# The inverse softmax sums of an eight-core attention kernel: from 4-byte pieces to 1 KB pieces on their way through DRAM

## The chip, the cores and the metric

The kernel runs on all eight cores of one Trainium2 chip. Each core takes four of the 32 images and works alone; nothing is exchanged between cores. The metric is the device time of the slowest core, in microseconds (us). The profile shows one execution on its slowest core, here core 4. A core has five engines with instruction streams of their own: TensorE (PE, with its weight loads as PEld), VectorE (DVE), ScalarE (ACT), GpSimd (POOL) and SyncE (SP), which here issues every DMA of the program. Sixteen DMA engines move the data.

## What is computed

Two attention blocks follow each other on images of 128 channels and 1024 tokens (32 x 32). Each block, cut to what matters:

```python
x_norm = group_norm(x, gamma, beta)              # 32 groups in block 0, 8 in block 1
q, k, v = (x_r @ W.T + b for W, b in ...)        # x_r: 1024 tokens x 128 channels
sim  = einsum('bnc,bmc->bnm', q, k) * 128 ** -0.5
attn = softmax(sim, axis=-1)                     # 1024 x 1024 for each image
out  = einsum('bnm,bmc->bnc', attn, v) @ Wo.T + bo
return x + out
```

All is float32. Precision is kept by splitting each operand of the big products into a high and a low part, so each product is three matmuls.

## The kernel before

**Steps.** Four images through two blocks make eight attention passes, numbered b = 0 to 7. The program is software-pipelined in steps a = 1 to 8. Step a makes scores and exponentials of pass a, tile by tile (eight tiles of 128 queries, one to a *slot*, slots 0 to 7), while the probabilities of pass a-1 are turned (keys onto the partitions, where queries were) and multiplied with the values. The order is written out by hand for each engine; nothing is scheduled by a planner. Each engine works through its own list and stops at semaphores.

**Softmax.** `maxima` (VectorE, L1270) adds the row term and finds each row's maximum; `exponentials` (ScalarE, L811) makes exp and its row sum. Nothing is divided then. When all eight tiles of a pass are done, `reciprocals(a-1)` (VectorE, L1281) makes 128 x 8 inverse sums at the start of step a. The products accumulate in `ps_out` as channels x queries, 512 queries (a half) at a time, so the division has to be by column: `scaled_output` (VectorE, L1318) multiplies the half by `scale`, a 128 x 1024 tile that holds all 1024 inverse sums on every partition. `scaled_output(0, a-1)` stands in slot 5 of step a, `scaled_output(1, a-2)` in slot 1 (step 1: slots 3 and 7); the first product of the next half waits for it, since there is one `ps_out`.

**How the inverse sums get onto every partition.** They go through DRAM. `write_inverses` (SyncE, L517) stores `inv_sum` transposed, so that one query is one 4-byte element; `spread_inverses` (SyncE, L525) reads the 4 KB back to all 128 partitions.

**Moved tiles.** From pass 1 on, the first four tiles of each pass are not turned by TensorE but by DMA: GpSimd separates the 16-bit halves of the probabilities (`halve`, L620), SyncE writes them to DRAM (`write_halves`, L499; 512 KB a tile, the fourth in two parts), and transposing DMAs bring them back (`fetch_transposed`, L510). The DMA of a tile is one issue; the fourth tile is fetched in two. In the next step ScalarE takes the turned tiles in quarters (`high_moved`, L788 and L793): quarter 0 waits for the first parts of all four tiles, quarter 2 for the last part.

**SyncE's order.** All this stands in one list: for each step, `write_inverses`, the first tile's write, `spread_inverses`, the second tile's write, then fetches and writes in turn, and the wait of each blocks what stands behind it. In steps 6 and 7 a finished image is stored in between (L492).

**Halving a tile.** `halve(a, 0)` on GpSimd stands behind the group statistics of the next image, and these wait for `scattered_terms` in slot 1 of VectorE's list.

## Time and profile before

| | |
|---|---|
| Median of two runs | 374.38 us (373.77 to 374.99) |
| The profiled execution | 373.61 us |
| Its span, core 4, first to last instruction | 371.9 us |
| Spans of the other cores | 367.4 to 370.9 us |
| Busy of the span: PE, DVE, ACT, POOL | 75%, 60%, 52%, 34% |
| Mean granted TensorE clock, core 4 | 0.890 of full |
| DMA queue of SyncE, share of 16 engines | 68.5% |

The span is the core's own; 1.7 us of the execution lie around it. No engine is busy all the time: the kernel is bound by waits between engines and the DMA queue, and the rows below are about these. A row `A <- B` in the view of waits says that A's engine sat idle until B finished; "issue" as a releaser means that the profile names nothing.

### The profile page before, as it was taken

The numbers are of one execution on the slowest core, as the hardware profiler recorded it, in microseconds if no ns is written. First come the engines' busy times: TensorE is split into PE (matmuls) and PEld (weight loads), VectorE is DVE, ScalarE is ACT, GpSimd is POOL, SyncE is SP. The second block draws the span as 40 slices with busy tenths as digits, with TensorE's granted clock in tenths as the row PEclk, the third lists the DMA queues.
The fourth block names the chain that finished last, engine by engine and source line by source line (L and its number), as shares of the span: only waits on it lengthen the run. The fifth ranks groups of instructions, "written<-read, shape, count | busy, mean of one in ns | idle before, by whom it ended". The sixth has DMA issues, their size and how long they took to land.

```text
span 371.9 us, 3949 instructions; the slowest of 8 cores (367.4 to 371.9 us)
## 1 busy us (share of the span) xinstructions
PE 277.3 (75%) x1305; PEld 224.1 (60%) x1305; DVE 222.4 (60%) x405; ACT 193.9 (52%) x312; POOL 127.0 (34%) x141
## 2 busy tenths in 40 slices
PE   7999816979549955987949765997849693847535
PEld 7888615857438734765738644786638572735433
DVE  2999314779537963676738773687636681523342
ACT  1497311679615774476725765387715682322400
POOL 3453404276710537015641347116620260102000
PEclk9999955999959998799889999699869998796958
DMA  7205859915699195977599295977799496990040
GB/s 179 104 3 19 9 85 191 197 13 26 41 232 199 12 38 150 209 114 25 33 231 184 38 34 125 242 110 23 41 245 208 53 37 123 224 182 0 0 141 28
DMA packets 76948, 38.57 MB, mean 104 GB/s; under 512 B 67840, under 2 KB 71936, under 8 KB 76928
## 3 DMA queue, kind: packets, MB, share of 16 engines
q1 hardware_dynamic: 76928, 38.32, 68.5%
q8 instruction: 10, 0.16, 0.3%
q14 instruction: 10, 0.08, 0.2%
HBM read 6.82 MB, written 16.81 MB: 64 GB/s over the span
## 4 chain that ended last, share of the span: by engine, by line
DMA 44%; SPq 17%; PE 16%; issue 13%; DVE 6%; POOL 3%; ACT 2%; POOLq 0%; ACTq 0%; DVEq 0%
DMA planes<-halves 20%; DMA inverses<-inv_sum 16%; SPq L510 15%; DMA probs<-planes 6%; DMA scale<-inverses 3%; PE ps_out L905 2%; DVE ps_scores L1270 2%; PE ps_out L906 2%; PE ps_scores L878 2%; PE ps_out L907 2%; POOL halves L620 2%; DVE scaled L1318 1%; SPq L499 1%; PE ps_scores L989 1%; PE ps_scores L990 1%
## 5 line engine op out<-in xcount | busy, mean ns | idle before, releaser
L905 PE MATMUL ps_out<-probs_t_high,v_high 128*128 128x512 f32 x124 | 58.8, 474 | 75.9 <-DVE scaled L1318 66.4
L811 ACT ACTIVATE probs<-ps_scores,neg_max 128x1024 f32<-128x1024 f32 x62 | 69.2, 1115 | 62.9 <-DVE neg_max L1270 62.5
L1270 DVE CUSTOM_DVE_ANT_0 ps_scores<-ps_scores,row_term 128x1024 f32<-128x1024 f32 x62 | 76.0, 1226 | 21.4 <-PE ps_scores L992 20.8
L905 PEld LDWEIGHTS ps_out<-probs_t_high,v_high 128*128 128x128 f32 x124 | 25.9, 209 | 87.4 <-DVE scaled L1318 70.7
L620 POOL COPY halves<-probs 128x2048 uint16<-128x2048 uint16 (+1 forms) x35 | 53.5, 1551 | 41.3 <-ACT probs L811 38.1
L778 ACT ACTIVATE probs_t_high<-ps_trans 128x512 fp32r<-128x512 f32 x66 | 36.2, 596 | 50.3 <-PE ps_trans L1011 44.1
L907 PE MATMUL ps_out<-probs_t_high,v_low 128*128 128x512 f32 x124 | 53.9, 435 | 0.0
L906 PE MATMUL ps_out<-probs_t_low,v_high 128*128 128x512 f32 x124 | 53.8, 434 | 0.0
L989 PE MATMUL ps_scores<-hn_s_high,g_high 128*128 128x512 f32 x122 | 53.5, 439 | 0.0
L990 PE MATMUL ps_scores<-hn_s_low,g_high 128*128 128x512 f32 x122 | 51.3, 421 | 0.0
L1318 DVE TENSOR_TENSOR scaled<-ps_out,scale 128x512 f32<-128x512 f32 x16 | 11.0, 687 | 65.2 <-issue 45.5
L1288 DVE TENSOR_TENSOR probs_t_low<-ps_trans,probs_t_high 128x512 fp32r<-128x512 f32 x66 | 42.6, 684 | 8.0 <-ACT probs_t_high L778 7.9
L642 POOL TENSOR_TENSOR image<-scaled,image 128x512 f32<-128x512 f32 x14 | 19.0, 1359 | 74.0 <-DVE scaled L1318 74.0
L1011 PE MATMUL ps_trans<-identity,probs 128*128 128x128 f32 x264 | 36.0, 280 | 8.9 <-DVE probs_t_low L1296 6.0
L1011 PEld LDWEIGHTS ps_trans<-identity,probs 128*128 128x128 f32 x264 | 31.7, 146 | 16.4 <-issue 9.0
L788 ACT ACTIVATE probs_t_high<-probs 128x1024 fp32r<-128x1024 f32 x27 | 28.4, 1057 | 23.4 <-DMA probs<-planes 21.0
L992 PE MATMUL ps_scores<-hn_s_high,g_low 128*128 128x512 f32 x122 | 40.0, 411 | 0.0
L1296 DVE TENSOR_TENSOR probs_t_low<-ps_trans,probs_t_high 128x1024 fp32r<-128x1024 f32 x24 | 29.2, 1216 | 17.8 <-ACT ps_trans L793 17.7
L907 PEld LDWEIGHTS ps_out<-probs_t_high,v_low 128*128 128x128 f32 x124 | 26.4, 213 | 6.6
L906 PEld LDWEIGHTS ps_out<-probs_t_low,v_high 128*128 128x128 f32 x124 | 26.6, 214 | 3.9
L989 PEld LDWEIGHTS ps_scores<-hn_s_high,g_high 128*128 128x128 f32 x122 | 25.6, 209 | 5.1
L990 PEld LDWEIGHTS ps_scores<-hn_s_low,g_high 128*128 128x128 f32 x122 | 25.2, 207 | 5.1
(158 smaller groups left out, 363.9 us busy)
## 6 DMA issues: line engine op xcount, KB each, us to landing
planes<-halves SPq DMA_DIRECT2D x21, 512.0 KB, 7.7
scale<-inverses SPq DMA_DIRECT2D x8, 512.0 KB, 6.5
planes<-halves SPq DMA_DIRECT2D x14, 256.0 KB, 4.6
image<-in_x SPq DMA_DIRECT2D x3, 512.0 KB, 7.1
out<-image SPq DMA_DIRECT2D x3, 512.0 KB, 6.2
probs<-planes SPq DMA_TRANSPOSE x35, 6.9
image<-in_x SPq DMA_DIRECT2D x2, 256.0 KB, 3.4
w_raw<-in_weights SPq DMA_DIRECT2D x4, 128.0 KB, 5.3
```

The source lines that it names most:

```text
L510: sp.dma_start_transpose(probs[b % 2][:, tile, keys].bitcast(U16).rearrange("p (k q) -> p k q", q=2 * P), planes[n].rearrange("p h k -> (p ...
L620: pool.tensor_copy(halves[n % PLANES][:, :, keys], probs[b % 2][:, tile, keys].bitcast(U16) .rearrange("p (k h) -> p h k", h=2)).then_inc( ...
L811: act.activation(probs[parity][:, tile, :], scores_banks(a, tile)[:, :], ACT.Exp, scale=-1.0, bias=neg_max[parity][:, tile:tile + 1], accu ...
L905: pe.matmul(ps, stationary[HIGH], moving[HIGH], start=start, stop=False)
L906: pe.matmul(ps, stationary[HIGH], moving[LOW], start=False, stop=False)
L907: return pe.matmul(ps, stationary[LOW], moving[HIGH], start=False, stop=stop)
L989: pe.matmul(ps, queries[HIGH], hn_split[parity][HIGH][:, keys], start=True, stop=False)
L990: pe.matmul(ps, queries[HIGH], hn_split[parity][LOW][:, keys], start=False, stop=False)
L992: mm = pe.matmul(ps, queries[LOW], hn_split[parity][HIGH][:, keys], start=False, stop=True)
L1011: mm = pe.transpose(trans_banks(b, quarter)[:, at:at + P], probs[b % 2][:, 4 * half + j, key:key + P], identity[:, :])
L1270: dve.tensor_tensor_reduce(out=banks[:, :], in0=banks[:, :], in1=row_term[parity][:, tile:tile + 1].broadcast_to([P, N]), scale=-1.0, scal ...
L1288: dve.tensor_tensor(low_part[:, part], trans_banks(b, quarter)[:, part], high_part[:, part].bitcast(F32), ALU.subtract).then_inc(trans_emp ...
```

## The change

The inverse sums still go through DRAM, but in another form. After `reciprocals`, VectorE runs one more instruction, `inverse_rows`: the 128 x 8 inverse sums are read with each element repeated 32 times (128 x 8 x 32) and put through its transpose of 32 x 32 blocks. In the result every partition holds the 256 inverse sums of its own block of 32 partitions, in 1 KB. `write_inverses` stores these 128 rows of 1 KB, so that DRAM holds 32 equal rows of 4 KB (in the order block, tile, query); `spread_inverses` reads the 32 rows four times, so that each partition gets one row of 4 KB. As the order within a row is now another, `scaled_output` reads and writes with one more level in its access patterns (tile, block, query).

The wait for the earlier write to DRAM moves from `reciprocals` to `inverse_rows`, and in SyncE's list `spread_inverses` moves ahead of the first tile's write.

```diff
-        inverses = nc.dram_tensor("inverses", [STEPS, TILES, P], F32, kind="Internal").ap()
+        inverses = nc.dram_tensor("inverses", [STEPS, BLOCK, N], F32, kind="Internal").ap()
+        inv_rows = [sb(f"inv_rows{i}", [P, TILES * BLOCK]) for i in (0, 1)]
...
+        def by_block(buffer):
+            return buffer.rearrange("p (t r q) -> p t r q", r=P // BLOCK, q=BLOCK)
...
             def write_inverses(b):
-                sp.wait_ge(inv_sum_ready, b + 1)
-                sp.dma_start(inverses[b].rearrange("t p -> p t"), inv_sum[b % 2][:, :],
-                             allow_slow_non_contiguous=True) \
+                sp.wait_ge(inv_rows_ready, b + 1)
+                sp.dma_start(inverses[b].rearrange("j (r c) -> r j c", c=TILES * BLOCK), inv_rows[b % 2][:, :]) \
                     .then_inc(inverses_written[b % 2], 16)
             def spread_inverses(b):
                 sp.wait_ge(inverses_written[b % 2], 16 * (b // 2 + 1))
                 wait(sp, out_scaled, 2 * (b - 1))
-                sp.dma_start(scale[b % 2][:, :],
-                             inverses[b:b + 1].rearrange("b t p -> b (t p)").broadcast_to([P, N])) \
+                sp.dma_start(scale[b % 2][:, :], inverses[b:b + 1].broadcast_to([P // BLOCK, BLOCK, N])) \
                     .then_inc(scale_loaded[b % 2], 16)
             for b in range(MOVED_FROM, STEPS):
                 write_inverses(b - 1)
+                spread_inverses(b - 1)
                 write_halves(b, 0)
-                spread_inverses(b - 1)
                 write_halves(b, 1)
...
                 dve.wait_ge(exp_done, TILES * (b + 1))
-                if b > 1:
-                    dve.wait_ge(inverses_written[b % 2], 16 * (b // 2))
                 dve.reciprocal(inv_sum[b % 2][:, :], row_sum[b % 2][:, :]).then_inc(inv_sum_ready, 1)
+            def inverse_rows(b):
+                dve.wait_ge(inv_sum_ready, b + 1)
+                wait(dve, inverses_written[b % 2], 16 * (b // 2))
+                dve.transpose(inv_rows[b % 2][:, :].rearrange("p (t q) -> p t q", q=BLOCK),
+                              inv_sum[b % 2][:, :].rearrange("p (t q) -> p t q", q=1).broadcast_to([P, TILES, BLOCK])) \
+                    .then_inc(inv_rows_ready, 1)
...
                 wait(dve, out_done, 2 * (b - 1) + half + 1)
-                part = slice(half * HALF, (half + 1) * HALF)
-                dve.tensor_tensor(scaled[half][:, :], ps_out[:, :], scale[b % 2][:, part], ALU.mult) \
+                tiles = slice(half * TILES // 2, (half + 1) * TILES // 2)
+                dve.tensor_tensor(by_block(scaled[half][:, :]), by_block(ps_out[:, :]),
+                                  scale[b % 2][:, :].rearrange("p (r t q) -> p t r q", r=P // BLOCK, t=TILES)[:, tiles],
+                                  ALU.mult) \
                     .then_inc(out_scaled, 1)
```

The low parts were made by VectorE before and still are, but for most of those of the normalised image, which GpSimd makes in both kernels; the diff does not touch them.

How it moves instructions, at two places. SyncE's list from the end of step 1 into step 2; `inverses`, `scale`, `planes` are the targets named above. Before:

```order
L510 DMA_TRANSPOSE probs<-planes 128x4x256 [waits last_part_written]
L517 DMA inverses<-inv_sum 128x8x1 [waits inv_sum_ready]
L499 DMA planes<-halves 128x2048 [waits halves_ready]
L525 DMA scale<-inverses 128x1024 [waits inverses_written1]
L499 DMA planes<-halves 128x2048 [waits halves_ready]
L510 DMA_TRANSPOSE probs<-planes 128x8x256 [waits halves_written0]
```

The same place with the change:

```order
L516 DMA_TRANSPOSE probs<-planes 128x4x256 [waits last_part_written]
L523 DMA inverses<-inv_rows 4x32x256 [waits inv_rows_ready]
L531 DMA scale<-inverses 128x1x1024 [waits inverses_written1]
L505 DMA planes<-halves 128x2048 [waits halves_ready] x2
L516 DMA_TRANSPOSE probs<-planes 128x8x256 [waits halves_written0]
```

The read back of the inverse sums, and with it the wait for their write, now stands ahead of the first tile's write. The write's shape in DRAM has an outermost dimension of 4, where it had 128.

VectorE's list at the start of step 2, before:

```order
L1165 TENSOR_REDUCE group_sum<-gathered 128x8
L1281 RECIPROCAL inv_sum<-row_sum 128x8
L1233 TENSOR_SCALAR row_term<-ps_front,r_bias 128x3
L1242 TENSOR_TENSOR v_low<-ps_front,v_high 128x384
L1270 ISA ps_scores,neg_max<-ps_scores,row_term 128x1024
```

And with the change:

```order
L1170 TENSOR_REDUCE group_sum<-gathered 128x8
L1284 RECIPROCAL inv_sum<-row_sum 128x8
L1291 STREAM_TRANSPOSE inv_rows<-inv_sum 128x256
L1238 TENSOR_SCALAR row_term<-ps_front,r_bias 128x3
L1247 TENSOR_TENSOR v_low<-ps_front,v_high 128x384
L1275 ISA ps_scores,neg_max<-ps_scores,row_term 128x1024
```

One instruction is added, ahead of the first maximum of the step (the row `ISA`); nothing else on VectorE changes its place.

## Rows read from the trace of the kernel before

**Rows 1.** the page: engine busy us (share of the span) xinstructions.

```profile
PE 277.3 (75%) x1305; PEld 224.1 (60%) x1305; DVE 222.4 (60%) x405; ACT 193.9 (52%) x312; POOL 127.0 (34%) x141
```

**Rows 2.** waits: who waited for whom, us in total, times, longest.

```profile
DVE scaled L1318 <- issue: 45.5, 6, 10.3
...
DVE scaled L1318 <- DMA scale<-inverses: 15.9, 2, 10.3
```

**Rows 3.** waits of SyncE's queue, same columns.

```profile
SPq L525 <- DMA inverses<-inv_sum: 102.4, 8, 20.4
```

**Rows 4.** timeline, VectorE: start us, us, engine, line, work [idle before <-releaser].

```profile
58.41 0.69 DVE L1318 TENSOR_TENSOR scaled<-ps_out,scale 128x512 f32<-128x512 f32 x1 [10.32 <-DMA scale<-inverses]
...
79.87 0.20 DVE L1281 RECIPROCAL inv_sum<-row_sum 128x8 f32<-128x8 f32 x1 [0.71 <-ACT probs L811]
...
106.29 0.69 DVE L1318 TENSOR_TENSOR scaled<-ps_out,scale 128x512 f32<-128x512 f32 x1 [8.08 <-issue]
...
112.56 1.23 DVE L1270 CUSTOM_DVE_ANT_0 ps_scores<-ps_scores,row_term 128x1024 f32<-128x1024 f32 x1 [2.64 <-PE ps_scores L992]
...
120.00 0.19 DVE L1281 RECIPROCAL inv_sum<-row_sum 128x8 f32<-128x8 f32 x1
...
358.34 0.69 DVE L1318 TENSOR_TENSOR scaled<-ps_out,scale 128x512 f32<-128x512 f32 x1 [10.32 <-issue]
```

**Rows 5.** timeline, SyncE's queue: three issues of step 3, one of step 7.

```profile
129.23 0.34 SPq L499 DMA_DIRECT2D planes<-halves  x1
141.45 0.33 SPq L525 DMA_DIRECT2D scale<-inverses  x1
...
144.63 3.82 SPq L510 DMA_TRANSPOSE probs<-planes  x1
...
312.76 4.42 SPq L510 DMA_TRANSPOSE probs<-planes  x1
```

**Rows 6.** chain of waits in order of time: start us, us, what.

```profile
32.08 17.94 DMA inverses<-inv_sum
...
161.01 1.30 SPq L510
...
330.32 12.88 DMA probs<-planes
...
359.88 0.43 PE ps_out L906
...
365.86 0.23 PE ps_out L906
```

**Rows 7.** timeline, ScalarE: the first copy of moved data, steps 3, 4, 8.

```profile
120.88 1.06 ACT L788 ACTIVATE probs_t_high<-probs 128x1024 fp32r<-128x1024 f32 x1 [0.44 <-DMA probs<-planes]
...
163.43 1.06 ACT L788 ACTIVATE probs_t_high<-probs 128x1024 fp32r<-128x1024 f32 x1 [1.93 <-DMA probs<-planes]
...
334.20 2.00 ACT L788 ACTIVATE probs_t_high<-probs 128x1024 fp32r<-128x1024 f32 x2 [5.94 <-DMA probs<-planes]
```

**Rows 8.** groups by line: xcount | busy us, mean ns | idle before.

```profile
L1296 DVE TENSOR_TENSOR probs_t_low<-ps_trans,probs_t_high 128x1024 fp32r<-128x1024 f32 x24 | 29.2, 1216 | 17.8 <-ACT ps_trans L793 17.7
...
L1300 DVE TENSOR_TENSOR probs_t_low<-probs,probs_t_high 128x1024 fp32r<-128x1024 f32 x3 | 3.7, 1221 | 6.9 <-ACT probs_t_high L788 6.9
...
L1162 DVE STREAM_TRANSPOSE gathered<-gather 128x64 f32<-128x64 f32 x6 | 1.5, 245 | 0.2
```

**Rows 9.** DMA, all issues: the input vectors, 128 rows of 48 bytes.

```profile
column<-in_vectors SPq DMA_DIRECT2D x1, 6.0 KB, 3.9
```

**Rows 10.** DMA issues 107.4:108 and 50.3:51.5 us; last column, us to landing.

```profile
planes<-halves SPq DMA_DIRECT2D x1, 512.0 KB, 4.2
...
planes<-halves SPq DMA_DIRECT2D x1, 512.0 KB, 9.2
```

**Rows 11.** page, issues: count, KB each, median us to landing.

```profile
scale<-inverses SPq DMA_DIRECT2D x8, 512.0 KB, 6.5
```

**Rows 12.** windows: us, busy of PE PEld DVE ACT POOL, PEclk, DMA, GB/s.

```profile
276.00:278.00 2.00, 2.00 (x6) 1.56 (x5) 0.89 (x2) 0.99 (x2) 0.00 (x0) 0.50 1.15 334
```

More of the change, by code:

```diff
@@ L221, in two_blocks @@
         inv_sum_ready = sem("inv_sum_ready")
+        inv_rows_ready = sem("inv_rows_ready")
         inverses_written = [sem(f"inverses_written{i}") for i in (0, 1)]
@@ L1374, in opening @@
                 reciprocals(0)
+                inverse_rows(0)
                 statistics_of_half(2, two, 1)
@@ L1398, in step @@
                         reciprocals(a - 1)
+                        inverse_rows(a - 1)
                     if a == 1 and slot in (3, 7):
```

## The prediction, made before the changed kernel had run

> **What bounds the kernel now.** I read the page's busy shares first: TensorE, the busiest engine, is at work 75% of the span [rows 1], so the time lies in waits. The view of waits says which: `scaled_output` on VectorE stands still for 45.5 + 15.9 = 61.4 us in eight waits, one in each step [rows 2]. Two of the eight are put down to the read of the inverse sums, the six others to nothing, but they are the same instruction. The reader is to see in SyncE's own waits that this queue waits 102.4 us in eight times for the 4 KB write of the inverse sums [rows 3], and in the chain that the first of these writes takes 17.94 us [rows 6], with hardly anything else in flight.
>
> The write does harm twice. VectorE's timeline shows the first: it stops in slot 5 until `scale` is there, 10.32 us in step 1, 8.08 in step 2, 10.32 in step 8 [rows 4]. SyncE's timeline shows the second: in step 3 the first tile's write is issued at 129.23, but the queue stands at the write of the inverse sums until 141.45, and the first fetch comes only at 144.63, when the tile's write has landed, 15.4 us after its issue [rows 5], where a write of the same size, between two fetches, took 4.2 us [rows 10]. From that fetch on the queue is busy with fetches until 161.01 + 1.30 = 162.31 [rows 6], and ScalarE takes the first turned quarter at 163.43, after a wait for DMA [rows 7]. So there are two loops of equal length, VectorE's with its stop and the queue's. To win, both must get shorter, and the longer one decides.
>
> **Part 1: VectorE's stop.** Gone if `scale` lands before slot 5. The added transpose delivers 128 x 256; one of 128 x 64 took 245 ns, and 1024 elements took 1221 ns in another instruction, so about 1.02 ns an element [rows 8]: 0.25 + 192 x 1.02 ns = 0.45 us, and with its wait for the reciprocal 0.6. As 128 x 1024 operands in strided pieces took 1221 ns where plain ones took 1216 [rows 8], I cost the finer access patterns of `scaled_output` at nothing; their pieces are of 32 elements, shorter than those, and I bound them at 0.7 us more for each of 16 instructions, a second 128 x 512 pass.
>
> What the 1 KB write takes, no row shows. Below, it is the landing of 128 pieces of 48 bytes, 3.9 us [rows 9]; above, the 17.94 us of today. I take 5, near the lower end, since it has as many pieces as the vectors and an eighth of today's 1024. Read back in 6.5 us [rows 11], `scale` is there some 12 us after the reciprocals. Slot 5 comes 18 us after them (step 2: reciprocals at 79.87, stop from 106.29 - 8.08 = 98.21 on [rows 4]). So all 61.4 us of stops can go. TensorE, idle behind each stop, starts again at half clock: 0.43 us a matmul just after one, 0.23 later [rows 6]. VectorE therefore waits 2.64 us for scores in slot 6 [rows 4], half of which, 1.3 us, I put down to the clock.
>
> A step without a stop is then, from step 2, 18.34 us before it and 120.00 - 106.29 = 13.71 after it, less 1.3, plus 0.6: 31.35 us on the engines.
>
> **Part 2: the queue's loop.** Let H be the time at which ScalarE takes the first turned quarter. All that follows hangs on it: the exponentials of the next tile stand behind it on ScalarE, `halve` behind these, the tile's write behind that.
> - H to the issue of the first tile's write: 129.23 - 120.88 = 8.35 us in step 3 [rows 5, 7]. It stays.
> - Today, 15.4 us until it lands. With the inverse sums out of the way: 4.2 us at best, 9.2 with the read of the inverse sums just ahead of it [rows 10]. I take 6, nearer to the lower one: the queue is free at H - 1.1 [rows 6, 7] and issues the write of the inverse sums then, so the read leaves at about H + 4, over four us ahead of the tile.
> - First fetch to the next H: 163.43 - 144.63 = 18.80 us in step 3, and 334.20 - 312.76 = 21.44 in step 7, where an image is stored in between [rows 5, 7]. It stays; its fetches, writes and their landings are the same.
>
> The loop is 8.35 + 6 + 18.80 = 33.15 us in steps 2 to 5 and 35.79 in steps 6 and 7. It is longer than the engines' 31.35, so it decides: the stop's gain is not had in full.
>
> The queue is moved past, too: the first tile's write now waits for that of the inverse sums. This costs nothing while that one, issued at H - 1.1, lands within 9 us, by H + 8.35; behind the tile stand all fetches, so past that point each us is lost in every step.
>
> At this place a form of the transfers matters. The new write and read have an outermost dimension of 4 where the old ones had 128, as the order of the queue shows for the write. If a transfer is shared out by that dimension, four engines carry the 512 KB of the read, 131 KB each. The busiest stretch I found moved 334 GB/s on sixteen, 20.9 each [rows 12]: 6.3 us. In the write of 4.2 us each engine moved a sixteenth of 512 KB [rows 10]; at that rate a fourth takes 16.8. At 6.3 the sum stays as it is (the four are free at H + 10.3, the tile lands by H + 14.5, 6.1 after its issue). Halfway between the two, the four are free at H + 15.5, the tile lands at H + 19.7, 11.3 after its issue, and six steps grow by 5.3 each: 32 us. I cannot see from this trace how transfers are shared out, so I let the sum stand and keep this as a rival. The Trainium skill ("DMA: Bandwidth & Descriptors", the section on why a DMA increments its semaphore by 16) speaks for it: the engines used are the largest number up to 16 that divides the slowest dimension of both sides, here 4 for write and read, where the old ones have 16.
>
> **Part 3: both ends.** Step 1 to the second reciprocals: 79.87 less the stop of 10.32 and 1.3 of clock, plus 0.6 [rows 4]: 68.85. The queue's loop is not yet closed there. After the last H: today 371.9 - 334.20 = 37.7 us [rows 7]. In it the last fetched part lands 12.88 us after the last fetch, at 343.20 [rows 6], because today's write is in flight beside it; without it, the part is there when it is wanted. That saves 7 us of ScalarE's wait, but TensorE is at work at half clock for some 4 of them, so I take 3. The stop of 10.32 goes [rows 4]. That leaves 24 us; 20 if all 7 count, 27 if neither the 3 does.
>
> **The sum.** 68.85 + 4 x 33.15 + 2 x 35.79 + 24 = 297.0 us of span, against 371.9. The execution was 1.7 us longer than its span, 373.6; and the median is 0.8 above it, 374.4. So 297.0 + 1.7 + 0.8 = 299.5. I say 299. The tile's landing alone moves it from 289 (4.2 us) to 319 (9.2).
>
> **The rivals.**
> - A, *the engines decide.* The fetches run faster once no 4-byte pieces and no late read are among them, and the loop falls below 31.35: 68.85 + 6 x 31.35 + 24 + 2.5 = 283. For it: in step 3 the window from fetch to H holds the read and the second tile's write, both of which now come earlier. Against it: SyncE is busy issuing nearly all through it. 18%.
> - B, *four engines.* As above, the tile's write stands behind the read on the four engines that carry it: 299 + 32 = 331. For it, the shapes; against it, that the range of rates reaches down to where nothing is lost. 15%.
> - C, *the write lands in 9 to 16 us.* Something but the number of pieces holds it up, say to 13: the tile's issue moves from H + 8.35 to H + 12.3, 299 + 6 x 3.9 = 322. 7%.
> - D, *slower.* The write still takes some 20 us, as the longest of SyncE's waits does today (20.4 [rows 3]): it is a matter of its landing in DRAM, not of its pieces. Then the stops stay, and the tile's write, ahead of the read before, is behind it. Its issue is at H - 1.1 + 20.4 + 0.4 = H + 19.7, the first fetch 9.2 later at H + 28.9, today at 144.63 - 120.88 = H + 23.75: 5.15 a step, six steps, 374 + 31 = 405. It decides from a landing of about 15 us on (H - 1.1 + 15.2 + 0.4 + 9.2 = H + 23.7). Against it: larger transfers land in 4.2 us. 5%. Just about that point lies *no change*, 3%: the stops half gone, the fetches no earlier.
>
> **How the numbers follow.** The forecast, both loops shortened and the queue's deciding, has 52%. The range 282 to 328 holds it with the bounds of the tile's landing, A but for its edge, most of C and somewhat under half of B; D, no change and the rest of B are out. 2%, about what a measurement of this kernel can tell from no change, is 7.5 us. Faster by more: 52 + 18 + 15 + 7 = 92%; within 3%; slower 5%.
>
> **What would show it.** Right: `inverse_rows` near 0.45 us; the write's landing near 5 us; no wait at `scaled_output` above 1 us in slot 5; the first fetch 14 to 15 us after ScalarE's first copy; steps of 33 us; SyncE's wait at the read's line down from 102 us to under 40; TensorE busy over 85%. A: ScalarE's waits for moved data gone and TensorE near 95%. B: the read's landing over 10 us. C and D: SyncE's wait there is still above 70 us. The prediction is wrong above all if the first tile's write lands later than 9 us after its issue, or if the chain of waits runs through some third loop, say GpSimd's `halve`, which I took as fixed.

## The result, and the profile after

The changed kernel takes 281.94 us (median of 11 runs), the kernel before 374.9 us (10 runs beside them). The ratio is 0.751, with a 95% interval of 0.746 to 0.756: 25% faster. I forecast 299 us with a range of 282 to 328; the measured time lies at its lower edge, just outside. The profiled execution took 281.95 us, its span on the slowest core is 280.2 us. In some executions the cores of one half of the chip show a lower clock and the time is some per cent longer (292.21 and 296.18 us among the 11 here); a ratio is taken from the others alone, a median of times from all, so the two can move apart.

The page of the changed kernel, its engines (busy us and share of the span), TensorE's granted clock in 40 slices, and the lines of the chain that ended last:

```profile
PE 253.1 (90%) x1305; PEld 208.3 (74%) x1305; DVE 225.4 (80%) x413; ACT 192.9 (69%) x312; POOL 127.0 (45%) x141
...
PEclk9999999999999999999999999999999999998699
...
SPq L516 15%; DVE ps_scores L1275 8%; DMA probs<-planes 6%; DMA planes<-halves 4%; DMA scale<-inverses 4%; PE ps_out L910 4%; PE ps_trans L1016 4%; PE ps_out L911 3%; PE ps_out L912 3%; ACT probs L816 3%; PE ps_scores L883 3%; DVE probs_t_low L1308 3%; POOL halves L625 2%; PE ps_scores L994 2%; PE ps_scores L995 2%
```

TensorE is now at work 90% of the span where it was 75% [rows 1], and its clock stays at the upper level but for the end: the mean granted clock of this core is 0.988 of full, where it was 0.890. The write of the inverse sums, 16% of the chain before, is gone from its first places.

The waits (who waited for whom, us in total, times, longest), to be held against [rows 2]:

```profile
ACT probs_t_high L793 <- DMA probs<-planes: 7.0, 4, 2.5
...
DVE scaled L1330 <- PE ps_out L912: 4.1, 2, 2.6
...
DVE scaled L1330 <- DMA scale<-inverses: 2.8, 1, 2.8
```

VectorE's eight stops of 61.4 us are one of 2.8, in step 1. The 4.1 us behind products are at the end, where nothing else is left. SyncE's own waits, against [rows 3]:

```profile
SPq L523 <- DVE inv_rows L1291: 39.3, 6, 27.7
SPq L505 <- POOL halves L625: 38.7, 15, 5.4
SPq L516 <- DMA planes<-halves: 30.7, 7, 9.1
SPq L531 <- DMA inverses<-inv_rows: 22.8, 8, 3.3
```

The queue waited 102.4 us for the write of the inverse sums; it waits 22.8 now (L531). Of the rest, it mostly waits for work to be there: for the transposed sums (L523, 27.7 us of it at the start of the program) and for halved tiles (L505).

VectorE's timeline (start us, us, engine, line, work), against [rows 4]:

```profile
32.71 0.45 DVE L1291 STREAM_TRANSPOSE inv_rows<-inv_sum 128x256 f32<-128x256 f32 x1
...
47.61 0.69 DVE L1330 TENSOR_TENSOR scaled<-ps_out,scale 128x512 f32<-128x512 f32 x1 [2.82 <-DMA scale<-inverses]
...
66.45 0.20 DVE L1284 RECIPROCAL inv_sum<-row_sum 128x8 f32<-128x8 f32 x1 [0.71 <-ACT probs L816]
...
97.15 0.19 DVE L1284 RECIPROCAL inv_sum<-row_sum 128x8 f32<-128x8 f32 x1
...
140.53 1.83 DVE L1212 SCALAR_TENSOR_TENSOR shift<-scattered,gain,column 128x1 f32<-128x1 f32 x1
```

The added transpose takes 0.45 us. Steps are from one reciprocal to the next: 97.15 - 66.45 = 30.7 us, then 32.1; the four that follow are 30.8, 32.3, 30.6 and 30.3, where they were 40 to 43. Last, SyncE's timeline in steps 1 and 4 (as [rows 5]) and ScalarE's first copies of moved data in steps 3, 4, 5 and 8 (as [rows 7]):

```profile
33.19 0.68 SPq L523 DMA_DIRECT2D inverses<-inv_rows  x1
36.65 0.56 SPq L531 DMA_DIRECT2D scale<-inverses  x1
37.25 2.34 SPq L505 DMA_DIRECT2D planes<-halves  x2
48.71 1.98 SPq L516 DMA_TRANSPOSE probs<-planes  x1
...
138.21 2.17 SPq L505 DMA_DIRECT2D planes<-halves  x2
144.42 3.16 SPq L516 DMA_TRANSPOSE probs<-planes  x1
```

```profile
98.97 1.06 ACT L793 ACTIVATE probs_t_high<-probs 128x1024 fp32r<-128x1024 f32 x1 [1.36 <-DMA probs<-planes]
...
129.55 1.05 ACT L793 ACTIVATE probs_t_high<-probs 128x1024 fp32r<-128x1024 f32 x1
...
162.09 1.06 ACT L793 ACTIVATE probs_t_high<-probs 128x1024 fp32r<-128x1024 f32 x1 [1.57 <-DMA probs<-planes]
...
255.70 2.00 ACT L793 ACTIVATE probs_t_high<-probs 128x1024 fp32r<-128x1024 f32 x2 [2.51 <-DMA probs<-planes]
```

The 1 KB write is through in 36.65 - 33.19 = 3.5 us. In step 4 the first tile's write leaves at 138.21 and the first fetch at 144.42. In step 1 the tile's write stands right behind the read and the first fetch comes only 48.71 - 37.25 = 11.5 us later; the read, issued at 36.65, ends VectorE's stop at 47.61, after 11 us. ScalarE waits for moved data at the start of step 3 (1.36 us at 98.97), not of step 4 (129.55), again of step 5 (1.57 at 162.09), then of steps 7 and 8. Two loops of nearly equal length can look so.

### The profile page after: what moved, and what is told of

It is laid out like the page before. It is cut to its first block, busy times and chain, and to the rows that moved or that the text cites. A ratio compares the mean times of both kernels' runs of the same rounds, so it can differ in the third digit from the quotient of the medians.

```text
span 280.2 us, 3957 instructions; the slowest of 8 cores (274.0 to 280.2 us)
## 1 busy us (share of the span) xinstructions
PE 253.1 (90%) x1305; PEld 208.3 (74%) x1305; DVE 225.4 (80%) x413; ACT 192.9 (69%) x312; POOL 127.0 (45%) x141
## 4 chain that ended last, share of the span: by engine, by line
PE 30%; SPq 17%; DVE 17%; DMA 16%; issue 10%; ACT 6%; POOL 3%; DVEq 0%; ACTq 0%; POOLq 0%
SPq L516 15%; DVE ps_scores L1275 8%; DMA probs<-planes 6%; DMA planes<-halves 4%; DMA scale<-inverses 4%; PE ps_out L910 4%; PE ps_trans L1016 4%; PE ps_out L911 3%; PE ps_out L912 3%; ACT probs L816 3%; PE ps_scores L883 3%; DVE probs_t_low L1308 3%; POOL halves L625 2%; PE ps_scores L994 2%; PE ps_scores L995 2%
## 5 line engine op out<-in xcount | busy, mean ns | idle before, releaser
L625 POOL COPY halves<-probs 128x2048 uint16<-128x2048 uint16 (+1 forms) x35 | 53.5, 1551 | 31.4 <-ACT probs L816 31.4
L910 PE MATMUL ps_out<-probs_t_high,v_high 128*128 128x512 f32 x124 | 53.5, 432 | 9.8 <-DVE scaled L1330 9.7
L994 PE MATMUL ps_scores<-hn_s_high,g_high 128*128 128x512 f32 x122 | 49.9, 409 | 0.0
L911 PE MATMUL ps_out<-probs_t_low,v_high 128*128 128x512 f32 x124 | 49.3, 398 | 0.0
L912 PE MATMUL ps_out<-probs_t_high,v_low 128*128 128x512 f32 x124 | 49.3, 397 | 0.0
L995 PE MATMUL ps_scores<-hn_s_low,g_high 128*128 128x512 f32 x122 | 48.0, 393 | 0.0
L1016 PEld LDWEIGHTS ps_trans<-identity,probs 128*128 128x128 f32 x264 | 30.2, 140 | 15.7 <-issue 10.6
L997 PE MATMUL ps_scores<-hn_s_high,g_low 128*128 128x512 f32 x122 | 37.8, 391 | 0.0
L910 PEld LDWEIGHTS ps_out<-probs_t_high,v_high 128*128 128x128 f32 x124 | 23.7, 191 | 18.2 <-DVE scaled L1330 11.6
L793 ACT ACTIVATE probs_t_high<-probs 128x1024 fp32r<-128x1024 f32 x27 | 28.4, 1057 | 10.1 <-DMA probs<-planes 7.0
L912 PEld LDWEIGHTS ps_out<-probs_t_high,v_low 128*128 128x128 f32 x124 | 23.7, 191 | 5.7
L997 PEld LDWEIGHTS ps_scores<-hn_s_high,g_low 128*128 128x128 f32 x122 | 22.9, 188 | 5.3
L911 PEld LDWEIGHTS ps_out<-probs_t_low,v_high 128*128 128x128 f32 x124 | 23.9, 193 | 3.4
L994 PEld LDWEIGHTS ps_scores<-hn_s_high,g_high 128*128 128x128 f32 x122 | 23.0, 188 | 4.1
```

The lines of the kernel that those rows point to most:

```text
L625: pool.tensor_copy(halves[n % PLANES][:, :, keys], probs[b % 2][:, tile, keys].bitcast(U16) .rearrange("p (k h) -> p h k", h=2)).then_inc( ...
L910: pe.matmul(ps, stationary[HIGH], moving[HIGH], start=start, stop=False)
L911: pe.matmul(ps, stationary[HIGH], moving[LOW], start=False, stop=False)
L912: return pe.matmul(ps, stationary[LOW], moving[HIGH], start=False, stop=stop)
L994: pe.matmul(ps, queries[HIGH], hn_split[parity][HIGH][:, keys], start=True, stop=False)
L995: pe.matmul(ps, queries[HIGH], hn_split[parity][LOW][:, keys], start=False, stop=False)
```

## The experiments

The runs were made in four groups, each on one chip and beside the kernel before, whose median was 374.6 to 383.9 us in the four. The changed kernel itself had a ratio of 0.751 in the group of the result and 0.731 in another, so only a comparison within a group is sharp; one across groups is called so. H is, as in the prediction, the time of ScalarE's first copy of moved data in a step.

### One part of the change undone at a time

**The order alone undone.**

```diff
                 write_inverses(b - 1)
-                spread_inverses(b - 1)
                 write_halves(b, 0)
+                spread_inverses(b - 1)
```

> The changed kernel (282 us) with one part undone: in SyncE's list the read of the inverse sums stands behind the first tile's write again, as before the change. Theory 1 (the form of the write is what counts, but the place of the read matters since it now takes about 11 us to land, as step 1 of the changed kernel shows): the read leaves about 5 us later, at H + 9, lands at H + 20, two us after slot 5, so scaled_output stops some 2 us in steps 2 to 7: 288 to 295 us. Rival (the read needs the 6.5 us it needed before): it lands at H + 15.5, no stop, and the first tile's write is ahead of the read: 280 to 283 us.

Measured: 294.1 us, ratio 0.766 (0.761 to 0.772). Its waits, the same three groups as above:

```profile
ACT probs_t_high L793 <- DMA probs<-planes: 14.6, 6, 4.9
...
DVE scaled L1330 <- issue: 4.3, 5, 1.3
...
DVE scaled L1330 <- DMA scale<-inverses: 3.2, 1, 3.2
```

The size is theory 1's (the changed kernel is not in this group; the ratio lies above both that it had), the mechanism only half. VectorE's stops are 1.3 us at most in steps 2 to 6 and 3.2 in step 1, less than I had. What grew is ScalarE's wait for moved data, from 7.0 to 14.6 us: the read, slow as it is, now lies beside the second tile's write and the fetches, and from the first fetch to the next H it is 20.5 to 23.6 us (17 to 18 in the changed kernel), although the first fetch comes 3 us after the tile's write. The issue of this fetch alone keeps SyncE busy for 8.0 to 9.2 us, against 2.0 to 3.2 in the changed kernel.

**The form alone undone.** The kernel before, with the order of the change.

```diff
                 write_inverses(b - 1)
+                spread_inverses(b - 1)
                 write_halves(b, 0)
-                spread_inverses(b - 1)
```

> The kernel before (374 us) with one part of the change: the read of the inverse sums stands ahead of the first tile's write, while the write keeps its 1024 pieces of 4 bytes. It prices rival D of the prediction. Theory 1 (the write stays at 18 to 21 us, and now holds up the first tile's write and all fetches behind it): its issue at H + 19.7, the first fetch 5 to 9 us later, against H + 23.75 before: 1 to 5 us more in each of six steps, 380 to 405 us. Rival (the tile's write was held up in the DMA engines anyway, so that the order is nothing): 372 to 378 us.

Measured: 385.4 us beside 382.7 of the kernel before, ratio 1.005 (1.000 to 1.010). The absolute time is in theory 1's range only since the kernel before took 382.7 us on this chip; by the ratio the rival's number holds, and the order is worth nothing here. Its reason, that the tile's write was held up in any case, does not: the first fetch of steps 2 and 3 comes 26.8 and 26.6 us after H, where it came 22.5 and 23.8, as theory 1 had it; from step 4 on it comes 18.2 to 22.6 us after an H that is itself held up by the wait for data. Its waits:

```profile
ACT probs_t_high L788 <- DMA probs<-planes: 68.3, 7, 14.9
...
DVE scaled L1318 <- issue: 20.6, 4, 7.5
...
DVE scaled L1318 <- DMA scale<-inverses: 12.4, 1, 12.4
```

The stops fell from 61.4 to 33.0 us, and ScalarE's waits for moved data rose from 21.0 to 68.3: one wait has turned into the other. The issue of the first fetch, though, is short; in step 3 it keeps SyncE busy for 1.35 us where it was 3.82 [rows 5]:

```profile
151.18 1.35 SPq L510 DMA_TRANSPOSE probs<-planes  x1
```

Form and order together: 1.005 with the order alone, 0.766 with the form alone, 0.751 with both (0.731 in another group).

### What the transfers take by themselves

> The disputed transfers by themselves: behind the end of the changed kernel SyncE issues nine forms, three times each, waiting for each before the next. In order: (1) 1024 pieces of 4 bytes, as the write before; (2) 128 pieces of 4 bytes; (3) 1024 pieces of 32 bytes; (4) 128 pieces of 32 bytes; (5) 128 pieces of 1 KB with an outermost dimension of 4, the write of the change; (6) the same 128 KB with an outermost dimension of 128; (7) 512 KB read from one row of 4 KB, as before; (8) 512 KB read with an outermost dimension of 4, the read of the change; (9) the same with 32. Theory 1 (the number of pieces sets the write's time, the outermost dimension the number of engines): forms 1 and 3 about 18 us, 2 and 4 some 2 us, 5 about 3.4 and 6 about 2.3, 7 and 9 some 5 us, 8 some 9 to 11. Rival for the write (the size of a piece sets it): 2 and 4 are slow too, and 3 is faster than 1. Rival for the read (equal or different rows matter, not the outermost dimension): 8 and 9 alike, 7 other. Its time is of no use beyond that.

Its code, in short (`small`, `table` and `rows` are DRAM tensors of 8 x 128, 128 x 8 x 32 and 32 x 1024 elements):

```diff
+            forms = [
+                lambda: sp.dma_start(small.rearrange("t p -> p t"), inv_sum[0][:, :], ...),
+                lambda: sp.dma_start(small[0:1].rearrange("t p -> p t"), inv_sum[0][:, 0:1], ...),
+                lambda: sp.dma_start(table[:, :, 0:TILES], eights(inv_rows[0][:, 0:TILES * TILES])),
+                lambda: sp.dma_start(table[:, 0, 0:TILES], inv_sum[0][:, :]),
+                lambda: sp.dma_start(rows.rearrange("j (r c) -> r j c", c=TILES * BLOCK), inv_rows[0][:, :]),
+                lambda: sp.dma_start(table.rearrange("p t q -> p (t q)"), inv_rows[0][:, :]),
+                lambda: sp.dma_start(scale[0][:, :], rows[0:1].broadcast_to([P, N])),
...
+            for i, form in enumerate([f for f in forms for _ in range(3)]):
+                form().then_inc(form_done, 16)
+                sp.wait_ge(form_done, 16 * (i + 1))
```

SyncE's timeline behind the end of the kernel, where an issue starts when the one before it has landed (L564 to L570 are forms 1 to 6, L571, L572 and L574 forms 7 to 9):

```profile
361.12 0.33 SPq L565 DMA_DIRECT2D small<-inv_sum  x1
...
368.63 0.32 SPq L565 DMA_DIRECT2D small<-inv_sum  x1
...
376.73 0.56 SPq L567 DMA_DIRECT2D table<-inv_rows  x1
...
379.21 0.54 SPq L567 DMA_DIRECT2D table<-inv_rows  x1
...
386.96 0.32 SPq L568 DMA_DIRECT2D table<-inv_sum  x1
...
388.40 0.57 SPq L569 DMA_DIRECT2D rows<-inv_rows  x1
...
391.77 0.55 SPq L569 DMA_DIRECT2D rows<-inv_rows  x1
...
415.81 0.56 SPq L572 DMA_DIRECT2D scale<-rows  x1
...
425.65 0.53 SPq L572 DMA_DIRECT2D scale<-rows  x1
...
447.79 0.54 SPq L574 DMA_DIRECT2D scale<-rows  x1
...
451.62 0.51 SPq L574 DMA_DIRECT2D scale<-rows  x1
```

From one issue to the next:

| Form | us |
|---|---|
| 1: 1024 pieces of 4 bytes | 18.0, 25.1, 16.7 |
| 2: 128 pieces of 4 bytes | 15.6, 7.5, 8.1 |
| 3: 1024 pieces of 32 bytes | 2.5, 2.4, 2.4 |
| 4: 128 pieces of 32 bytes | 1.4 |
| 5: 128 pieces of 1 KB, outermost dimension 4 | 3.4, 3.4, 3.3 |
| 6: the same, outermost dimension 128 | 1.8 |
| 7: 512 KB read from one row, 128 | 3.8, 3.8, 4.5 |
| 8: the same from 32 rows, outermost dimension 4 | 9.8, 9.2, 9.3 |
| 9: the same from 32 rows, outermost dimension 32 | 3.7, 3.8 |

The view of windows gives the busy share of the sixteen DMA engines meanwhile (the last but one number; the last is GB/s), in forms 1, 8 and 9:

```profile
304.50:328.00 23.50, 0.00 (x0) 0.00 (x0) 0.00 (x0) 0.00 (x0) 0.00 (x0) 0.50 0.02 0
...
416.80:424.80 8.00, 0.00 (x0) 0.00 (x0) 0.00 (x0) 0.00 (x0) 0.00 (x0) 0.50 0.24 65
...
448.50:451.50 3.00, 0.00 (x0) 0.00 (x0) 0.00 (x0) 0.00 (x0) 0.00 (x0) 0.50 0.51 175
```

For the write my theory 1 fell: it is not the number of pieces. 1024 pieces of 32 bytes land in 2.4 us, and 128 of 4 bytes need 7.5 to 15.6. The 4-byte pieces are slow, and the DMA engines are busy only 0.02 of that time, so they hardly move anything while the queue waits; whether the pieces are slow for their size alone, or because those of forms 1 and 2 lie next to each other in DRAM and come from different partitions, is open, since 4-byte pieces spaced apart were not tried. For the read and for the 128 KB theory 1 holds: 8 and 9 differ by their outermost dimension alone (4 or 32), and 9.2 us become 3.7; 5 and 6 likewise, 3.4 and 1.8. That is the rule of the Trainium skill which the prediction cites ("DMA: Bandwidth & Descriptors", on why a DMA increments its semaphore by 16), and these numbers agree with it. So does the busy share: 0.24 with form 8, where four engines of sixteen would be 0.25, and 0.51 with form 9.

### The read on sixteen engines

```diff
-                sp.dma_start(scale[b % 2][:, :], inverses[b:b + 1].broadcast_to([P // BLOCK, BLOCK, N])) \
+                sp.dma_start(scale[b % 2][:, :],
+                             inverses[b].rearrange("j (o c) -> j o c", o=1).broadcast_to([BLOCK, P // BLOCK, N])) \
```

> The changed kernel (282 us), with the read's shape turned: since all 32 rows in DRAM are equal, partition p reads row p // 4 and not p mod 32, so the outermost dimension of the source is 32 where it was 4; bytes, pieces and their size stay. Theory 1 (a transfer is shared out by its outermost dimension: four engines carried the read, sixteen do now): the read lands in 5 to 8 us instead of 11; the stop of 2.8 us in step 1 goes, and the first fetch of step 1 comes 3 to 5 us earlier; later steps gain little, since there the read is away before the tile's write: 277 to 281 us. Rival (the 11 us of step 1 come from the two tile writes issued right behind the read): still a stop of 2 to 3 us in step 1, 281 to 283 us.

Measured: 276.35 us, ratio 0.719 (0.710 to 0.727); again in the last group 274.8, ratio 0.732 (0.722 to 0.743). The changed kernel, in two other groups, had 281.9 us and 0.751, and 280.4 us and 0.731. The ratios across groups do not settle it, 0.732 against 0.731; the times, 276.4 and 274.8 against 281.9 and 280.4, stand apart, and so do the steps below. So it is some 2% faster, by a comparison across groups, and a little more than expected. SyncE's timeline in steps 1 and 5:

```profile
36.07 2.31 SPq L505 DMA_DIRECT2D planes<-halves  x2
42.10 1.96 SPq L516 DMA_TRANSPOSE probs<-planes  x1
...
164.88 2.17 SPq L505 DMA_DIRECT2D planes<-halves  x2
167.64 2.34 SPq L516 DMA_TRANSPOSE probs<-planes  x1
```

In step 5 the tile's write is through in 167.64 - 164.88 = 2.8 us, where the changed kernel takes 4.9 to 6.4; only in step 6 is it 4.4 here. I had said that later steps gain little there; they gain 3 us in the queue's loop. In step 1 the first fetch follows the tile's write after 42.10 - 36.07 = 6.0 us instead of 11.5, and the stop there is gone. ScalarE's waits for moved data are down to 3.4 us in two times, from 7.0 in four, and steps 2 to 6, from one reciprocal to the next, are 30.6 to 30.9.

### Which loop is the longer one

**The first tile's write earlier.** On GpSimd, `halve(a, 0)` is put ahead of `output(1, a - 2)` and `reciprocal_of_scattered(a + 1)`.

```diff
+                    halve(a, 0)
                     if a > 2:
...
-                    for tile in range(MOVED):
+                    for tile in range(1, MOVED):
                         halve(a, tile)
```

> The changed kernel (282 us), with GpSimd's list altered: the halving of the first tile stands ahead of the addition of the previous output and of the reciprocal root, so the first tile's write leaves about 3.3 us earlier (H + 5 instead of H + 8.35). Theory 1 (the queue's loop is 31.4 us and the engines' 30.7; ScalarE waits for moved data only in every second step): those waits go, 1.5 us in each of three or four steps: 276 to 279 us. Rival 1 (the queue's loop still decides, as the prediction had it): 6 x 3.3 us less, 262 to 266 us, or down to where the engines stop it. Rival 2 (the engines alone decide, and the later reciprocal root costs): 281 to 285 us.

Measured: 282.7 us, ratio 0.738 (0.732 to 0.744), in the group in which the read on sixteen engines had 0.719: no gain against the changed kernel's time in other groups. That is the range of rival 2, but not for its reason. The tile's write left at H + 5.1 to 5.5 instead of 8.4 to 8.7, but took 8.5 to 10.1 us to land instead of 4.9 to 6.4. All that was gained waited behind the read; in the last run below, with the same early halving and the read on sixteen engines, the write lands in 4.2 us.

**More work for VectorE.** In slot 6 of steps 2 to 7, one product of 128 x 512 into an unused buffer, on the kernel with the read on sixteen engines.

```diff
+                    if 1 < a < STEPS and slot == 6:
...
+                        dve.tensor_tensor(pad[:, :], still, still, ALU.mult) \
+                            .then_inc(pad_done, 1)
```

> The base with one more VectorE instruction in slot 6 of steps 2 to 7, a product of 128 x 512 into a buffer that nobody reads, 0.69 us by the rows of that size. It asks whether VectorE sets the engines' loop of 30.7 us. If it does: 6 x 0.69 = 4 us more. If TensorE does (busy 92% of the span): under 1.5 us more.

> The changed kernel with the read shared out over sixteen engines, unaltered, as the base of the two runs beside it on the same chip: 274 to 278 us, ratio 0.71 to 0.725.

Measured: ratio 0.734 (0.720 to 0.747) beside 0.732 of the base, some 0.5 us; the medians are 277.1 and 274.8 us. VectorE's timeline of the base, then with the added product, reciprocals of steps 3 and 4:

```profile
94.71 0.19 DVE L1285 RECIPROCAL inv_sum<-row_sum 128x8 f32<-128x8 f32 x1
...
125.66 0.20 DVE L1285 RECIPROCAL inv_sum<-row_sum 128x8 f32<-128x8 f32 x1
```

```profile
95.08 0.19 DVE L1287 RECIPROCAL inv_sum<-row_sum 128x8 f32<-128x8 f32 x1
...
117.96 1.07 DVE L1427 TENSOR_TENSOR pad<-w_raw 128x512 f32<-128x512 f32 x1
...
126.03 0.19 DVE L1287 RECIPROCAL inv_sum<-row_sum 128x8 f32<-128x8 f32 x1
```

The added instruction took 1.07 us here, and the step is 126.03 - 95.08 = 30.95 us, as in the base; the others from 2 to 6 differ by 0.03 us at most. VectorE does not set the step.

**More work for TensorE.** Three more matmuls of 128 x 512 in slot 6 of the same steps.

```diff
+                            if half == 0 and tile == 6 and a > 1:
+                                for _ in range(3):
+                                    pe.matmul(ps, queries[HIGH], hn_split[parity][HIGH][:, keys], start=True, stop=True)
```

> The base with three more matmuls of 128 x 512 in slot 6 of steps 2 to 7, copies of the first one of the tile's scores, whose result the next one overwrites; 0.23 us each in the chain of waits, 0.7 us a step. If TensorE sets the loop: 6 x 0.7 = 4 us more. If it has slack in that slot: under 1.5 us more.

Measured: 278.7 us, ratio 0.744 (0.736 to 0.752), 3.9 us above the base. Its reciprocals of steps 3 and 4:

```profile
99.30 0.19 DVE L1288 RECIPROCAL inv_sum<-row_sum 128x8 f32<-128x8 f32 x1
...
130.96 0.19 DVE L1288 RECIPROCAL inv_sum<-row_sum 128x8 f32<-128x8 f32 x1
```

The step is 31.66 us, 0.71 longer, and the other steps from 2 to 6 are 0.70 to 0.73 longer, as much as three matmuls at 0.23 us; only the last, from 7 to 8, is not. These five make 3.6 of the 3.9 us. (The profiled execution reached its second reciprocals 3.9 us late, in a step without added work; that is not part of this reading.) TensorE sets the engines' loop.

### The late read and the late second write

On the kernel with the read on sixteen engines:

```diff
                 write_inverses(b - 1)
-                spread_inverses(b - 1)
                 write_halves(b, 0)
+                sp.wait_ge(halves_written[moved_tile(b, 0) % PLANES], 16 * (moved_tile(b, 0) // PLANES + 1))
+                spread_inverses(b - 1)
```

> The changed kernel with the read of the inverse sums shared out over sixteen engines (276 us), but with the read and the second tile's write held back until the first tile's write has landed, as the 4-byte write held them back in the kernel before. It asks why the stretch from the first fetch to the next H fell from 18.8 and 21.4 us to 17.3. Theory 1 (it was the late read and the late second write, on which the second fetch waits): the stretch is 18.5 to 21 us again, ScalarE waits for moved data in most steps, 282 to 290 us. Rival (it was the DMA traffic of the 4-byte pieces themselves): the stretch stays under 17.5, 276 to 279 us.

Measured: 281.65 us, ratio 0.735 (0.730 to 0.740): between the ranges of theory 1 and the rival. From the first fetch to the next H it is 18.3 us in steps 2 to 5 and 20.2 and 20.3 in steps 6 and 7. But its base without the late read (in another group) has 19.5, 19.9 and 19.6 there: when the first fetch comes early, the stretch is filled with waiting for halved tiles or for the engines, so its length alone decides nothing. Taken from H to H, steps 2, 6 and 7 are 32.0, 34.8 and 31.4 us against 30.8, 32.9 and 29.5 of the base, the others within 0.3. So holding read and second write back costs 1.2 to 1.9 us in a step in which the queue's loop decides, and 4.7 us from H of step 2 to H of step 8. Of the 1.9 us in steps 6 and 7, 1.5 and 1.2 lie ahead of the first fetch, where the queue now has the read and the second write to issue.

What the two do inside the stretch is seen in the time for which the issues of fetches keep SyncE busy. The first fetch of step 3, with the read issued 1.2 us ahead of it:

```profile
107.23 0.58 SPq L531 DMA_DIRECT2D scale<-inverses  x1
...
108.46 5.12 SPq L516 DMA_TRANSPOSE probs<-planes  x1
```

The same from SyncE's timelines of the other runs, steps 2 to 7:

| Kernel | Issue of the first fetch, us | All five issues of a step, mean, us |
|---|---|---|
| Before: 4-byte write, read and second write late | 3.8 to 4.9 | 15.6 |
| The form alone undone: 4-byte write, new order | 1.4 to 2.8 | 12.9 |
| Changed; the same again | 2.0 to 3.2; 1.8 to 2.9 | 13.4; 13.3 |
| Read on sixteen engines; the same again | 2.3 to 3.4; 2.2 to 3.6 | 13.4; 14.2 |
| The same, read and second write held back | 4.7 to 5.8 | 15.2 |
| The order alone undone: late read on four engines | 8.0 to 9.0 | 18.1 |

The issues are short with either form of the write when the read and the second tile's write are away early, and long with either form when they leave just ahead of the first fetch. So it is the order that shortened them, and not the 4-byte pieces that were gone; that part of theory 1 holds.

### Two versions that beat both kernels

With the read on sixteen engines, `store(b - IMAGES - 2)` moved behind the last fetch of its step:

```diff
                 write_halves(b, 2)
-                if b >= IMAGES + 2:
-                    store(b - IMAGES - 2)
...
                 fetch_transposed(b, 3, 1)
+                if b >= IMAGES + 2:
+                    store(b - IMAGES - 2)
```

> The changed kernel with the read of the inverse sums shared out over sixteen engines (276 us), and the stores of images 0 and 1 in steps 6 and 7 moved behind the last fetch of the step. Theory 1 (with this read the queue's loop has slack in steps 2 to 5 and none in steps 6 and 7, where the store lies in it; ScalarE waits 1.9 and 1.5 us there): those waits go, 272 to 275 us. Rival (the waits come from something else in those steps): 275 to 278 us.

Measured: 275.0 us, at the meeting point of the two ranges, ratio 0.718 (0.714 to 0.722), in the same group as the changed kernel with 280.4 us and 0.731 (0.728 to 0.735):

> The changed kernel once more, unaltered, so that the runs of this call can be held against it on the same chip. Both theories: a ratio to the kernel before of 0.73 to 0.76, 280 to 285 us; ScalarE's waits for moved data in every second step.

The changed kernel's waits did not come in every second step this time: ScalarE waited 1.45, 0.17, 3.40 and 1.44 us at the start of steps 4, 6, 7 and 8. With the late stores these waits are gone, and the step from 7 to 8 is 28.97 us where its base had 30.7 and, in the later group, 30.2. What the late stores are worth against that base in the whole time, 275.0 us against 276.4 and 274.8 in other groups, is not shown. Then the halving first as well, by the edit shown above:

> As the run with the late stores, and the halving of the first tile ahead of the addition of the previous output and the reciprocal root on GpSimd, so that the first tile's write leaves 3.3 us earlier. Theory 1 (the engines' loop of 30.7 us decides now, and the queue's has slack): no more than 1 us against the run with the late stores, 271 to 275 us, every step 30.6 to 30.9 us. Rival (the queue's loop still decides somewhere): 268 to 271 us.

Measured: 272.7 us, ratio 0.712 (0.708 to 0.716). The median is 2.3 us lower, but the intervals of the ratios overlap, the steps are those of the run with the late stores to 0.02 us, and the spans 270.9 and 270.7; I read no further gain in it. Both are 2 to 3% faster than the changed kernel. The rest of the time is TensorE's: 93% of the span in the first of them.

## Why the prediction was wrong, point by point

- **What bounds the kernel: right.** One slow write made VectorE's stops and held up the queue; both went with its form.
- **Part 1, VectorE: right in the main.** 0.45 us forecast and measured for the transpose. The stops are gone but for 2.8 us in step 1, which I did not have: I took the read back at 6.5 us, and there it took 11. `scaled_output` takes 683 ns with the finer patterns, 687 before. The write lands in 3.4 to 4.0 us where I took 5. The reason I gave for it, the number of pieces, was wrong.
- **The engines' step: right,** 31.35 us forecast, 30.6 to 30.8 in steps 2, 4 and 6, in which nothing else decides. It is TensorE's loop, not VectorE's, as the two runs with added work show on the kernel with the read on sixteen engines.
- **Part 2, H to the tile's write: right,** 8.35 us forecast, 8.4 to 8.7 (7.2 in step 7).
- **Part 2, the tile's landing: right in size,** 6 forecast, 4.9 to 6.4 measured (mean 5.8). But the way was another, and that the 6 came out is in part luck: with the read on sixteen engines it is 2.7 us in five of six steps, below the 4.2 that I took as the best. I had kept that as rival B, at 331 us, from a landing of 11 us. The four engines were there; the read took 9.2 to 9.8 us by itself, in the lower part of my 6.3 to 16.8, but it left early enough to cost 3 us a step and not 5.3 on top of the 6. In step 1, where it does not leave early, the write took 11.5 us.
- **Part 2, first fetch to the next H: wrong, and this made the forecast wrong.** I wrote that it stays, 18.80 us in steps 2 to 5 and 21.44 in steps 6 and 7, 118.1 in all. Measured: 17.3, 17.4, 17.7, 16.7, 18.1 and 17.3, together 104.4. Those 13.7 us are most of the 16.8 by which the span was missed (297.0 against 280.2); from H of step 2 to H of step 8 I had 204.2 us, the trace has 255.70 - 66.69 = 189.0. 2.8 of them come from pricing six steps by two: the six stretches of the kernel before are 18.3, 18.8, 18.2, 17.6, 21.0 and 21.4, together 115.3. The other 10.9 are in the issues of the fetches, which I took as fixed: they kept SyncE busy for 15.6 us a step before and for 13.4 now, 13.1 us in six steps, a part of which shows as slack in the steps in which the engines decide. They are shorter since the read and the second tile's write no longer leave just ahead of the first fetch: held back again, 15.2 us; with the 4-byte write and the new order, 12.9. Rival A gave this as its reason, and the change itself had made it so. What of the DMA engines' load makes an issue long was not separated.
- **Part 3, both ends: right in the main.** The second reciprocals 68.85 forecast, 66.45 measured, 2.4 us less; after the last H 24 forecast, 280.2 - 255.70 = 24.5 measured.
- **The choice between the loops.** I let the queue's decide, by 1.8 us a step (33.15 against 31.35). From H to H the steps took 32.3, 30.6, 32.5, 30.6, 32.5 and 30.5 us, 31.5 in the mean, 0.8 above the engines' 30.7. That is near rival A, for the reason given there, at 283 us. But A had ScalarE's waits gone and TensorE near 95%, and 7.0 us of waits in four steps and 90% were measured; its number came out so well in part because its engines' step was 0.6 us too long, which is luck. It had 18%, and the range ended on it, at 282, as if a loop priced from one step of the trace had no error below.
- **D, slower: right that it did not come,** but its price was wrong: with the 4-byte write and the new order the time is the old one, not 31 us more. It counted the later fetches in full and kept the stops; the stops fell by 28.4 us, from 61.4 to 33.0.

## What to carry to other kernels

When a wait is taken out of a pipeline, work out the next loop from its own parts, and treat a stretch that was measured behind the wait as measured under its traffic: it may shrink with it. Where two loops come out within a few per cent, put the range around both. And look at the outermost dimension of each DMA on both sides: a broadcast from equal rows can be written so that it has 16 or more, and here that was worth some 2%. An order is worth trying again after the form has changed: by itself the new order gave nothing here, and with the new form it took 8.0 to 9.0 us for one fetch's issue down to 2.0 to 3.2.

## What the runs showed of the hardware that I had not expected

128 pieces of 4 bytes, 512 bytes in all, needed 7.5 to 15.6 us to land in DRAM, where 1024 pieces of 32 bytes needed 2.4. With 1024 pieces of 4 bytes under way the DMA engines were busy 0.02 of the time.

The issue of one transposing fetch kept SyncE busy for 1.4 to 9.2 us, depending on what had been issued just ahead of it (the table above).

A VectorE instruction of one column takes 1.83 us when it starts beside GpSimd's copy of a tile (the row 140.53 above), and ends with it:

```profile
140.45 1.89 POOL L625 COPY halves<-probs 128x2048 uint16<-128x2048 uint16 x1 [0.43 <-ACT probs L816]
```

The Trainium skill ("SBUF — State Buffer", "SBUF: two separate sides") says that the two engines take turns at one pair of ports and that the loser is blocked for the whole instruction; the rows agree, for GpSimd's copy starts first and both end together, 140.53 + 1.83 = 142.36 against 140.45 + 1.89 = 142.34. The changed kernel has five such instructions of 1.82 or 1.83 us (steps 2 to 6), the kernel before one, and four of 0.22 in its other steps: 6.4 us more of VectorE's time. They cost nothing as far as the added product of 1.07 us a step shows, which moved no step.
